# Graph convolution, masked attention and three norms: four of 32 transposed score tiles masked by VectorE, inverse roots on GpSimd

**Profiler page.** One profiled execution on the slowest core, in us unless ns is written; L12 is line 12 of the kernel. 1 busy time (PEld: TensorE's weight loads), 2 busy tenths in 40 slices (PEclk: granted clock), 3 DMA queues, 4 the chain that ended last, 5 costly groups with the idle time before them and its releaser, 6 DMA issues. The chain is left out here.

```text
span 951.7 us, 15590 instructions
## 1 busy us (share of the span) xinstructions
PE 871.3 (92%) x4684; PEld 561.0 (59%) x4684; DVE 776.5 (82%) x2384; ACT 756.5 (79%) x1875; POOL 132.5 (14%) x114
## 2 busy tenths in 40 slices
PE   5777999999999999999999999999999999979782
PEld 4654656656575666656575666657565666636341
DVE  6666676888889898888989898888989888786945
ACT  4145798888889888888889898888888888889961
POOL 4101010111112021111102011111102011111111
PEclk9977899999999999999999999999999999999997
DMA  5359435273655636274655627265554626264001
GB/s 157 52 70 124 68 59 81 45 99 67 79 90 83 97 51 102 41 105 75 79 90 76 102 44 104 45 95 85 79 90 68 103 44 99 36 83 75 8 17 44
DMA packets 49188, 71.59 MB, mean 75 GB/s; under 512 B 5329, under 2 KB 23761, under 8 KB 49105
## 3 DMA queue, kind: packets, MB, share of 16 engines
q1 hardware_dynamic: 49104, 70.60, 48.3%
HBM read 11.27 MB, written 8.39 MB: 21 GB/s over the span
## 5 line engine op out<-in xcount | busy, mean ns | idle before, releaser
L597 ACT ACTIVATE neg_s<-neg_s,neg_max 128x512 f32<-128x512 f32 x512 | 369.7, 724 | 83.9 <-DVE neg_max L781 82.1
L781 DVE CUSTOM_DVE_ANT_0 neg_s<-ps,negmask 128x512 f32<-128x512 f32 x512 | 332.7, 685 | 60.0 <-issue 33.1
L589 ACT ACTIVATE pt<-ps 128x512 f32<-128x512 f32 x512 | 275.2, 593 | 19.7 <-PE ps L476 19.7
L476 PE MATMUL ps<-q_stack,k_stack 98*128 98x512 f32 x512 | 269.1, 583 | 9.1 <-DMA q_stack<-c_rows 9.0
L472 PE MATMUL ps<-negmask_t,ident_b 128*128 128x512 bf16 x512 | 200.1, 391 | 10.3 <-ACT pt L589 10.3
L452 PE MATMUL ps<-k_stack,q_stack 96*128 96x512 f32 x512 | 178.2, 419 | 22.8 <-DVE c_rows L771 10.8
L452 PEld LDWEIGHTS ps<-k_stack,q_stack 96*128 96x128 f32 x512 | 99.0, 194 | 63.4 <-DVE neg_max L781 18.5
L472 PEld LDWEIGHTS ps<-negmask_t,ident_b 128*128 128x128 bf16 x512 | 49.5, 97 | 126.9 <-issue 71.8
L489 PE MATMUL ps<-pt,v 128*32 128x512 f32 x1024 | 123.8, 601 | 0.0
L476 PEld LDWEIGHTS ps<-q_stack,k_stack 98*128 98x128 f32 x512 | 102.9, 201 | 13.1 <-issue 12.6
L597 ACT ACTIVATION_READ_ACCUMULATOR neg_s<-neg_s,neg_max 128x1 f32 x512 | 101.1, 197 | 0.0
(11 more groups left out here) (96 smaller groups left out, 1418.6 us busy)
## 6 DMA issues: line engine op xcount, KB each, us to landing
q_stack<-stage_hi SPq DMA_DIRECT2D x64, 256.0 KB, 5.4
k_stack<-stage_hi SPq DMA_DIRECT2D x64, 256.0 KB, 7.7
q_stack<-stage_lo SPq DMA_DIRECT2D x32, 256.0 KB, 5.6
k_stack<-stage_lo SPq DMA_DIRECT2D x32, 256.0 KB, 9.9
out<-o SPq DMA_DIRECT2D x16, 512.0 KB, 6.0
x_raw<-in_x SPq DMA_DIRECT2D x31, 256.0 KB, 3.7
pt<-in_adj SPq DMA_DIRECT2D x2, 512.0 KB, 4.4
q_stack<-c_rows SPq DMA_DIRECT2D x64, 8.0 KB, 2.7
```

The costliest lines, as they stand in the source:

```text
L476: nc.tensor.matmul(ps[:, bank, :], k_stack[parity(b)][0:KC, h, m * P:(m + 1) * P], q_stack[parity(b)][0:KC, h, :], start=False, stop=True) ...
L589: nc.scalar.activation(pt[:, (b * UNITS + u) % PT_RING, n, :], ps[:, st_bank(u, n)[0], :], ACT.Exp).then_inc(p_exp, 1)
L597: nc.scalar.activation(neg_s[:, (b * TILES + k) % MS_RING, :], neg_s[:, (b * TILES + k) % MS_RING, :], ACT.Exp, bias=neg_max[:, parity(b), ...
L781: nc.vector.tensor_tensor_reduce(out=neg_s[:, (b * TILES + k) % MS_RING, :], in0=ps[:, SA + (k if k < 4 else k + 1 if k < 20 else k + 2) % ...
```

**Timings so far.**

| | before |
|---|---|
| median of three executions | 953.97 us (951.26 to 954.11) |
| the profiled execution, its own time | 953.49 us |
| its span in the profile | 951.7 us |
| TensorE matmul busy | 871.3 us (92%) |
| TensorE weight load busy | 561.0 us (59%) |
| VectorE busy | 776.5 us (82%) |
| ScalarE busy | 756.5 us (79%) |
| GpSimd busy | 132.5 us (14%) |
| mean granted TensorE clock | 0.969 of full speed |

**Computes.**

```python
def _layernorm(x, axis=-1, eps=1e-05):
    m = jnp.mean(x, axis=axis, keepdims=True)
    v = jnp.var(x, axis=axis, keepdims=True)
    return (x - m) / jnp.sqrt(v + eps)

    def _L0_gnn_ref(x, adj, weight, bias):
        deg = adj.sum(axis=1)
        deg_inv_sqrt = jnp.where(deg > 0, jax.lax.rsqrt(deg), 0.0)
        norm_adj = adj * deg_inv_sqrt[:, None] * deg_inv_sqrt[None, :]
        support = jnp.einsum('bni,io->bno', x, weight)
        output = jnp.einsum('nm,bmo->bno', norm_adj, support)
        return output + bias

    def _L1_gnn_ref(x, w_qkv, w_proj, b_proj, ln_gamma, ln_beta, attn_mask):
        ...
        attn = jnp.einsum('bhnd,bhmd->bhnm', q, k) * scale
        attn = jnp.where(attn_mask[None, None] == 0, -jnp.inf, attn)
        attn = jax.nn.softmax(attn, axis=-1)
        o = jnp.einsum('bhnm,bhmd->bhnd', attn, v).transpose(0, 2, 1, 3).reshape(b, n, d)
        o = o @ w_proj + b_proj
        mu = jnp.mean(o, axis=-1, keepdims=True)
        var = jnp.mean(jnp.square(o - mu), axis=-1, keepdims=True)
        ln = (o - mu) * jax.lax.rsqrt(var + LN_EPS) * ln_gamma + ln_beta
        return o + ln

    x = _layernorm(x + _L0_gnn_ref(...), axis=-1)
    x = _layernorm(x + _L1_gnn_ref(..., adj), axis=-1)
```

**Change tried.** Units 12 and 13 of each batch (two transposed tiles each) no longer open with the mask's matmul. VectorE adds the mask to the finished scores in PSUM (`mask_t`), in slots 8 and 9, and ScalarE's exponential of these tiles waits for VectorE. The inverse roots of the norms become a power with exponent -0.5 on GpSimd, and so does the root of the degrees at the start; the Newton steps stay. On VectorE the pieces `ln2_add` go from slots 8 and 9 to slots 7 and 10, `ln3_finish` from 13 to 12, and `split_x` from slots 1, 3, 5 and 6 to 13 and 15 (a step earlier), 3 and 4; GpSimd's `add_bias` and `add_beta` move too. The building of the mask table `negmask` goes from the first step to the second.

```diff
+    MASKED = (12, 13)
...
                 load_stack(minus(i, -1), 0, 1)
+                load_x(minus(i, -3), 0)
                 load_c(i, 0)
-                load_x(minus(i, -3), 0)
                 if not filling(i):
...
                         wait(pe, p_exp, upto(2 * UNITS, b, before + 1))
-                        nc.tensor.matmul(ps[:, bank, :], ident_b[:, :], negmask_t[:, m, :], start=True, stop=False)
+                        if u not in MASKED:
+                            nc.tensor.matmul(ps[:, bank, :], ident_b[:, :], negmask_t[:, m, :], start=True, stop=False)
                         if u % (2 * T) == 0 and n == 0:
                             pe.wait_ge(ones_loaded, 4 * 16)
                             pe.wait_ge(c_loaded[g], upto(32, b, 32))
                         nc.tensor.matmul(ps[:, bank, :], k_stack[parity(b)][0:KC, h, m * P:(m + 1) * P],
-                                         q_stack[parity(b)][0:KC, h, :], start=False, stop=True).then_inc(st_made, 1)
+                                         q_stack[parity(b)][0:KC, h, :], start=u in MASKED, stop=True).then_inc(st_made, 1)
...
-            at_hi_part(0)
-            at_hi_part(1)
-            act.wait_ge(deg_step, 4)
-            nc.scalar.activation(deg_root[:, :], deg[:, :], ACT.Sqrt).then_inc(root_made, 1)
-            at_hi_part(2)
-            at_hi_part(3)
             nc.scalar.preload_act_table_set("natural_log_exp_and_others")
+            for m in range(T):
+                at_hi_part(m)
             act.wait_ge(g_loaded, 32)
...
                     for n in range(2):
-                        act.wait_ge(st_made, upto(2 * UNITS, b, 2 * u + n + 1))
+                        if u in MASKED:
+                            act.wait_ge(st_masked, upto(2 * len(MASKED), b, 2 * MASKED.index(u) + n + 1))
+                        else:
+                            act.wait_ge(st_made, upto(2 * UNITS, b, 2 * u + n + 1))
                         if n == 0:
...
                     nc.scalar.activation(ln_sums[:, cols], sums[:, cols], ACT.Ln).then_inc(ln_sum_set, 1)
-
-            def inverse_root(b, n):
-
-                if live(b):
-                    step_sem, root_sem, steps, k, per, at = (
-                        (ln1_step, ln1_root, LN1_STEPS, 9, 2, 0), (ln2_step, ln2_root, LN2_STEPS, 9, 4, 0),
-                        (ln2_step, ln2_root, LN2_STEPS, 29, 4, 2))[n]
-                    act.wait_ge(step_sem, upto(steps, b, k))
-                    nc.scalar.activation(root[n][:, :], var_eps[n][:, :], ACT.Ln).then_inc(root_sem, 1)
-                    act.wait_ge(root_sem, upto(per, b, at + 1))
-                    nc.scalar.activation(root[n][:, :], root[n][:, :], ACT.Exp, scale=-0.5).then_inc(root_sem, 1)
...
                         z_hi_part(first, (s - 10) // 2)
-                    if s == 1:
-                        inverse_root(front, 0)
-                    if s == 7:
-                        inverse_root(back, 1)
-                    if s == 12:
-                        inverse_root(back, 2)
                     exp_t(*unit_of_slot(i, s))
...
             dve.wait_ge(root_made, 1)
-            deg_link(nc.vector.reciprocal(d_inv[:, :], deg_root[:, :]))
-            deg_link(nc.vector.tensor_tensor(deg_root[:, :], d_inv[:, :], d_inv[:, :], ALU.mult))
-            deg_link(nc.vector.scalar_tensor_tensor(deg_root[:, :], deg_root[:, :], -0.5, deg[:, :], ALU.mult, ALU.mult))
-            deg_link(nc.vector.scalar_tensor_tensor(d_inv[:, :], deg_root[:, :], 1.5, d_inv[:, :], ALU.add, ALU.mult))
+            deg_link(nc.vector.tensor_tensor(d_inv[:, :], deg_root[:, :], deg_root[:, :], ALU.mult))
+            deg_link(nc.vector.scalar_tensor_tensor(d_inv[:, :], d_inv[:, :], -0.5, deg[:, :], ALU.mult, ALU.mult))
+            deg_link(nc.vector.scalar_tensor_tensor(d_inv[:, :], d_inv[:, :], 1.5, deg_root[:, :], ALU.add, ALU.mult))
             deg_link(nc.vector.tensor_tensor(d_inv[:, :], d_inv[:, :], deg_pos[:, :], ALU.mult))
             def split_x(b, t):
                 if live(b):
                     if t == 0:
-                        wait(dve, gcn_sum, upto(2, b, 0))
+                        wait(dve, z_sum, upto(C, b, 0))
                     if t % 2 == 0:
...
+            def mask_t(b, u):
+
+                if live(b):
+                    for n in range(2):
+                        dve.wait_ge(st_made, upto(2 * UNITS, b, 2 * u + n + 1))
+                        bank = st_bank(u, n)[0]
+                        nc.vector.tensor_tensor(ps[:, bank, :], ps[:, bank, :], negmask_t[:, u // 2 % T, :],
+                                                ALU.add).then_inc(st_masked, 1)
+
             def tile_stats(n, chain, src, tiles):
...
                 if live(b):
-                    newton(0, ln1_step, LN1_STEPS, b, 9, ln1_root, upto(2, b, 2))
+                    newton(0, ln1_step, LN1_STEPS, b, 9, ln1_root, upto(1, b, 1))
                     for t in range(T):
...
                 if live(b):
-                    newton(1, ln2_step, LN2_STEPS, b, 9, ln2_root, upto(4, b, 2))
+                    newton(1, ln2_step, LN2_STEPS, b, 9, ln2_root, upto(2, b, 1))
...
                 if live(b):
-                    newton(2, ln2_step, LN2_STEPS, b, 29, ln2_root, upto(4, b, 4))
+                    newton(2, ln2_step, LN2_STEPS, b, 29, ln2_root, upto(2, b, 2))
                     for t in range(T):
...
                         ot_lo_part(last, (s - 6) // 8)
+                    if unit_of_slot(i, s)[1] in MASKED:
+                        mask_t(*unit_of_slot(i, s))
                     mask_and_max(i, 2 * s)
...
                         ln2_rstd(back)
-                    if s in (8, 9):
-                        ln2_add(back, s - 8)
+                    if s in (7, 10):
+                        ln2_add(back, s // 10)
                     if s == 11:
                         ln3_stats(back)
-                    if s == 13:
+                    if s == 12:
                         ln3_finish(back)
-                    if s in (1, 3, 5, 6) and not (first_step(i) and s < 5):
-                        split_x(minus(i, -2), (1, 3, 5, 6).index(s))
+                    if s in (3, 4):
+                        split_x(minus(i, -2), s - 1)
+                    if s in (13, 15):
+                        split_x(minus(i, -3), s // 15)
                     if s == 6 and first_step(i):
                         make_mask_t()
-                    if s == 12 and first_step(i):
+                    if s == 9 and filling(i):
                         make_masks()
...
             nc.gpsimd.memset(ones[:, :], 1.0).then_inc(ones_made, 1)
+            pool.wait_ge(ones_made, 1)
+            nc.gpsimd.memset(exponent[:, :], -0.5).then_inc(exponent_made, 1)
+            pool.wait_ge(exponent_made, 1)
+            pool.wait_ge(deg_step, 4)
+            nc.gpsimd.tensor_tensor(deg_root[:, :], deg[:, :], exponent[:, :], ALU.pow).then_inc(root_made, 1)
+
+            def inverse_root(b, n):
+
+                if live(b):
+                    chain, done, steps, k = ((ln1_step, ln1_root, LN1_STEPS, 9), (ln2_step, ln2_root, LN2_STEPS, 9),
+                                             (ln2_step, ln2_root, LN2_STEPS, 29))[n]
+                    pool.wait_ge(chain, upto(steps, b, k))
+                    nc.gpsimd.tensor_tensor(root[n][:, :], var_eps[n][:, :], exponent[:, :], ALU.pow).then_inc(done, 1)
+
             split_weight(0)
...
             def step(i):
-                first = minus(i, -2)
+                first, front, back = minus(i, -2), minus(i, -1), minus(i, 2)
                 for s in range(SLOTS):
-                    if s in (1, 6) and not first_step(i):
-                        add_bias(first, s // 6)
+                    if s == 1:
+                        inverse_root(front, 0)
+                    if s == 3 and not first_step(i):
+                        add_bias(first, 1)
                     if s in (4, 5):
-                        add_o(minus(i, 2), s - 4)
-                    if s in (10, 12):
-                        add_beta(i, s // 2 - 5)
+                        add_o(back, s - 4)
+                    if s == 7:
+                        inverse_root(back, 1)
+                    if s in (8, 10):
+                        add_beta(i, s // 2 - 4)
+                    if s == 12:
+                        inverse_root(back, 2)
+                    if s == 15:
+                        add_bias(minus(i, -3), 0)
             run(pool, step)
```

More of the change, by code:

```diff
@@ L133, in gcn_attention_resnorm_kernel @@
         wg_raw, wp_raw = yb_flat[:, 0:C, :], yb_flat[:, C:2 * C, :]
+        exponent = sb("exponent", [P, T])
         d_inv = sb("d_inv", [P, T])
@@ L148, in gcn_attention_resnorm_kernel @@
         ident_made, ones_made, deg_step, root_made = (sem(n) for n in ("ident_made", "ones_made", "deg_step", "root_made"))
+        exponent_made = sem("exponent_made")
         adj_t_made, at_hi_set, at_set, consts_made = (
@@ L155, in gcn_attention_resnorm_kernel @@
```

(1 more changed line is left out.)

**Effect.** The kernel now needs 5.5% more time.

The changed kernel takes 1005.35 us (median of six runs, 1003.5 to 1009.39) against 953.81 us; the ratio is 1.0549, with a 95% interval from 1.0522 to 1.0576. It is 51.5 us slower.

A forecast was written before the change was run, and what follows sets the result against it. The prediction took TensorE to bound the steady part. Some 10 us kept from the removed mask matmuls and 3 us from the earlier row statistics copy made 954 less 13, about 941 us, range 929 to 958 us.

The forecast's parts named there:

- TensorE sets the pace: Steady part: TensorE, busy 49.70 of 51 us, was taken to bound the kernel, with VectorE and ScalarE each about 45.
- the 14.7 us that the prediction counted as the saving: TensorE, 16 steps: four mask matmuls removed, 0.92 us per step, if TensorE can use all; about 10 us counted as kept.
- the estimate of 0.687: VectorE: each of four additions per step takes 0.687 us, 2.75 us together, raising VectorE to about 47.5 of 51 us.
- The prediction's own way to slower: Steps: late exponentials, full banks and late GpSimd power let VectorE set the step, 0.8 us longer, 966 us; slower had chance 0.17.
- In slots 8 and 9 the additions replace norm work: VectorE, slots 8 and 9: additions of 1.37 us each slot replace norm work of about four times 0.475 us.
- The sum: Whole kernel: 954 less 13, about 941 us.
- The copy of the row statistics: Slot 10, where TensorE waited 0.79 us in one step: comes up to half a microsecond earlier, a further 3 us or so.
- The start and the end should move little: Before and after the steady part: little change expected, with no size given.
- The power on GpSimd, a worry in the prediction: GpSimd: the power may come late for the norms, a part of the way to slower, with no size of its own.

**Why the prediction was wrong.**

The forecast was 941 us, 13 us faster; the change made the kernel 51.5 us slower, 1005.35 us.

The step that failed is the first one: "TensorE sets the pace" in the steady part, read from an average (TensorE busy 49.70 of 51 us, VectorE and ScalarE about 45). A step (one batch) has 16 slots; the reading holds for most of them and fails in slots 7 to 9, where the four transposed tiles lie whose mask was moved. Two windows of one step of the kernel before show it; the first runs from slot 0 to the end of slot 6, the second from slot 7 into slot 10 (matmul, weight load, VectorE, ScalarE and GpSimd busy, granted clock, DMA):

```profile
486.60:509.00 22.40, 22.09 (x138) 14.85 (x137) 19.54 (x62) 19.63 (x51) 3.87 (x3) 1.00 0.30 49
509.00:521.10 12.10, 11.43 (x55) 6.19 (x53) 11.50 (x37) 10.15 (x28) 1.29 (x1) 1.00 0.76 101
```

In slots 0 to 6 TensorE is busy 22.09 of 22.40 us and VectorE 19.54. In slots 7 to 9 VectorE has 11.50 of 12.10 us and TensorE 11.43. The busy times are nearly level there, so what decides is who waits: the row statistics, a norm's pieces and the row maxima meet on VectorE, and TensorE waited up to 0.8 us in a step for the copied row statistics, 9.6 us in all between 150 and 840 us. A matmul taken away there is not on the path: with the four mask matmuls left out and nothing in their place the kernel took 959.96 us, not about 940, and TensorE only waited longer for VectorE and for the DMA behind it. Of the 14.7 us that the prediction counted as the saving (four matmuls of 0.23 us in each of 16 steps), none was there to be had.

The additions were sized rightly (0.689 us each against the estimate of 0.687), but they were laid on the engine that set the pace in those slots. With nothing but the mask moved to VectorE the kernel before went to 988.42 us, 1.0368 times as long; in the changed kernel, putting the mask matmuls back saved 20.3 us (985.03 us). This is the main cause of the outcome, the larger of two: an off-path saving was paid with work on the path. The prediction's own way to slower named the mechanism, late exponentials on a VectorE without slack, and sized it at 0.8 us per step and 966 us; the measured steps are 41.0 us longer over fifteen, 2.7 us each, all parts of the change together.

The order made it worse. "In slots 8 and 9 the additions replace norm work" was true, but half of that norm work (`ln2_add`, four instructions, 1.75 us in all) went to slot 7, right ahead of the first additions, and an engine that runs in order comes late by all that stands before. TensorE waited 1.90 us a step, with the three PSUM banks of the transposed scores full. Moving those norm pieces behind the mask, with the same work on each engine, cut that wait to 0.62 us and the time to 989.38 us, 16.0 us less than the change.

The waits also cost clock. After one of these waits of 1.90 us the granted clock was at 0.50, the lower of TensorE's two levels, for 3.4 us, a loss of up to 1.7 us of full-speed work. In the thirteen steps from the second on, five of the changed kernel had no fall of the clock and took 55.25 us (median), five had 3.4 us at the lower level and took 56.81, and three had 6.8 us and took 57.84 to 58.04; before, none had a fall and the median was 53.68. So the clock holds an estimated 16 us of the 41.0 us of the steps (5 x 1.56 and 3 x 2.68), and the waits themselves and the other slots the rest. Not every wait of 1.90 us was followed by a fall, but with the norm pieces behind the mask and waits of 0.62 us none of the thirteen steps had one. From the mean granted clock and the span, the time at the lower level is 2 x (1 - 0.969) x 951.7 = 59 us before and 2 x (1 - 0.942) x 1006.6 = 117 us after. The sum had no term for the clock.

The copy of the row statistics, from whose earlier coming the forecast took 3 us, did come in time: slot 10 went from 3.85 to 2.78 us. But this only moved the time. With the mask and the split of x put back and the norm pieces left where the change has them, slot 10 also took 2.78 us, slots 8 and 9 took 3.90 and 5.42 us against 3.18 and 4.93 before, and the whole step 53.71 against 53.70: the 3 us were not there. In the changed kernel slots 8 and 9 grew by 1.92 and 2.10 us.

"The start and the end should move little" was wrong by 9.7 and 4.2 us. The moved split of x, which the sum did not hold at all, is the second cause: with it put back the changed kernel took 989.23 us, 16.1 us less, and the start (up to the first transpose of the row statistics) was back at 85.0 us (96.4 in the change, 86.7 before). In the first steps VectorE stood 6.86 and 7.56 us waiting for the load of x, where the longest such wait was 2.35 us before. In the steps slot 4 went from 2.77 to 3.47 us, and back to 2.76 with the split put back. At the end of the changed kernel the mask sits behind norm pieces once more:

```profile
976.29 1.89 DVE L778 TENSOR_TENSOR ps<-ps,negmask_t 128x512 f32<-128x512 f32 x3
977.02 1.79 ACT L593 ACTIVATE pt<-ps 128x512 f32<-128x512 f32 x3 [4.05 <-DVE ps L778]
977.67 0.80 PE L481 MATMUL ps<-q_stack,k_stack 98*128 98x512 f32 x1 [4.14 <-ACT pt L593]
```

TensorE (L481) waits 4.14 us there for ScalarE, which waits for the additions (L778).

The power on GpSimd, a worry in the prediction, is cleared together with the moved norm pieces: with both the mask and the split put back the kernel took 957.76 us, 1.0057 times before. One power takes 1.02 us, and VectorE waits for one in only five places of the whole trace, 5.6 us in all. How the 4 us divide between the roots and the norm slots was not tried. The two main costs overlap: each alone, on top of those 957.76 us, adds 31.5 us (mask) or 27.3 us (the split with its bias addition and its load), and both together 47.6. Which of the three moves around the split costs most was not tried apart.

**What to carry to other kernels.**

Before work is moved from the busiest engine to another, look at the slots in which it runs, not at the step: cut a window there, and compare the two engines' busy time in it; a kernel that is bound by TensorE on average can be bound by VectorE in just the slots that are touched. A cheap test is to leave the work out with nothing in its place: if the time does not fall, there is nothing to win by moving it. A wait on TensorE is also to be counted with the clock that may fall behind it. On an engine that runs in order, count what stands before the moved piece and what stands behind it: a piece that may wait for a DMA holds up all that follows, and a late consumer of a ring of three banks stops the engine that fills them.

The Trainium skill, in "Perfetto Trace Analysis", section "Optimization Strategy", says that a kernel can have several regimes, with the most contended engine changing over time. This trace agrees within one step of 54 us: TensorE is busy 22.09 of 22.40 us and VectorE 19.54, and then VectorE 11.50 of 12.10 and TensorE 11.43.

**What the runs showed of the hardware.**

The power of a 128x4 tile took 1.02 us on GpSimd, as measured on all 48 of them (mean 1017 ns), against about 0.4 us for ScalarE's Ln and Exp (about 0.2 us each); a 128x512 addition takes GpSimd 1.29 us, so the power is dear for its size.

The split of x (a scaling of a 128x256 tile in SBUF on VectorE) went from a mean of 355 to 488 ns. In the changed kernel one took 0.95 us at 359.02 us, while GpSimd ran an addition from 358.53 to 359.82 us, and ended 0.15 us after it:

```profile
358.53 1.29 POOL L973 TENSOR_TENSOR yb<-yb,o 128x512 f32<-128x512 f32 x1
359.02 0.95 DVE L687 TENSOR_SCALAR x_hi<-x_raw,d_inv 128x256 fp32r<-128x256 f32 x1
...
360.41 0.68 DVE L710 TENSOR_TENSOR o<-ps,bias_p 128x512 f32<-128x512 f32 x1
...
361.19 0.63 PE L385 MATMUL ps<-ident,y 128*128 128x128 f32 x4 [0.88 <-issue]
```

From 133 us on twelve of its splits took 0.58 to 1.47 us, every one beside a GpSimd instruction. The Trainium skill, in "SBUF — State Buffer", section "SBUF: two separate sides", says that GpSimd and VectorE (in a two-port mode, or with two inputs in SBUF) share one pair of ports as an exclusive lock, and that the one that starts second waits until the other's instruction is over. This trace agrees, with the 0.95 us beside 0.35 us for an undisturbed one.

The delay reached TensorE. In the program the second transpose of y in slot 4 (L385) waits for VectorE's addition L710, which stands behind this split, and TensorE stood 0.88 us before it. GpSimd's addition had its input at 357.88 us and came only at 358.53, onto the split, because the moved bias addition (357.28 to 358.57 us) stood ahead of it; with the split, its bias addition and its load in their old slots, slot 4 was as short as before.
